# Attention in a decoder layer: woven over the turns of a scan, two heads at a time in tiles of the array

## The chip, the cores and the metric

The kernel runs on one core of a Trainium2 chip. Its engines are PE (TensorE, matrix products into PSUM), DVE (VectorE), ACT (ScalarE), POOL (GpSimd) and SP (SyncE, which issues DMAs). Each has its own instruction queue, taken in order, and they wait for each other through semaphores. PSUM has eight banks of 512 float32 columns. The metric is the device time of one execution in microseconds (us), lower is better.

## What is computed

A decoder layer on x of 4 x 512 tokens x 512 channels: causal self attention with 16 heads of 32 channels and quantised projections, then a selective state-space block (a scan over the tokens) that is driven by a second input, then a mixture of eight experts.

```python
q = _bitlinear(x, w_q).reshape(B, S, H, D).transpose(0, 2, 1, 3)   # k and v likewise; H, D = 16, 32
attn = jnp.einsum('bhsd,bhtd->bhst', q, k) / np.sqrt(D).astype(np.float32)
causal = jnp.tril(jnp.ones((S, S), dtype=bool))
attn = jnp.where(causal[None, None], attn, NEG_INF)
attn = jax.nn.softmax(attn, axis=-1)
out = jnp.einsum('bhst,bhtd->bhsd', attn, v)
...
def step(state, xs):                                 # scan over 512 tokens, 16 states for each of 512 channels
    d_t, B_t, C_t, u_t = xs
    dA = jnp.exp(d_t[..., None] * A)
    state = state * dA + (d_t * u_t)[..., None] * B_t[:, None, :]
    y_t = jnp.einsum('ben,bn->be', state, C_t)
...
x = x + _L0_attn_ref(_layernorm(x, axis=-1), L0_attn_w_q, L0_attn_w_k, L0_attn_w_v, L0_attn_w_o)
x = x + _L0_xattn_ref(ctx_1024, _layernorm(x, axis=-1), ...)
x = x + _L0_ffn_ref(_layernorm(x, axis=-1), ...)
```

## The kernel before

The program has a front (layer norm, quantising, the state-space block's input), a main loop of 16 turns, a join (output projection, gate) and the experts. The change lies in the main loop and its edges.

A turn handles one of four batches b and one of four groups g of 128 channels, and with it four attention heads (128 channels are 4 x 32) and 16 steps n of the scan, one for each state. A step is spread over the engines. ACT writes `dA`, the exponential of delta times A, into one of two banks (L696), DVE or POOL makes `dBu`, the product of delta u with B (L1283, L509; DVE_DBU says whose step it is), DVE scans along the 512 tokens (L1300), POOL multiplies the state by C (`hC`, L516), and PE adds hC into the bank of y, transposed, three steps later (`accumulate`, L940). ACT's dA for step n + 2 waits for scan n, because there are two banks. SP loads B and C rows, spread over 128 partitions, three steps ahead; the rings hold four B and eight C tiles.

Attention of the same turn is put between these by tables of steps. In step 0 PE makes Q, K and V (`bank0`, `bank1`, `bank2`), DVE scales Q and K (qf, kf), ACT makes bf16 copies and takes V. In steps 1 to 6 PE makes the scores (`scores`, L958, K = 32 rows of the array, and the causal mask, L960), DVE takes each row's maximum (L1311). In step 7 the maxima are split in two bf16 parts and transposed (mT). From step 8 on (`scores_t`, L974) S transposed is made for one head at a time and one block of 128 keys at a time in float32, with Q masked to the head's rows (qz, L720) so that all 128 rows of the array are used; the causal mask (L976) and the subtraction of the maximum (L977) are added as products, ACT takes the exponential (L733), and PE multiplies by V with the exponentials as the stationary operand (`values`, L987, 128 x 33 results: 32 channels and the sum). DVE divides by the sum (L1289, L1290) when a head is through (HEAD_STEP). The softplus that makes the next turn's delta stands in steps 4 to 7 on ACT and 7 to 13 on POOL.

Eight banks: 0 is shared by Q, dt, mT and half of the heads' results; 1 and 2 hold K, V, scores and S; 3 scores and the other heads; 4 y; 5 delta u; 6 and 7 dA.

Of the kernel before, what the change touches and what calls it, by code (L numbers as in the profile page):

```python
# [26 lines left out]
NG = 4  # L27
# [81 lines left out]
def decoder_layer(nc, x, ctx_t, w_attn_t, in_w_t, ssm_par, xp_t, dt_w_t, router_t, wg_t, wu_t, wd_t,  # L109
                  k_square, k_sel, k_shift, k_head, k_route, out):  # L110
    x_tok = x.rearrange("b (t p) c -> b p t c", p=P)
    with ExitStack() as ctx:
# [27 lines left out]
        qf = take("qf", [P, S], F32, 2 * KB)  # L140
        kf = take("kf", [P, S], F32, 2 * KB)
# [4 lines left out]
        vf = take("vf", [P, TB, HG, HD + 1], F32, 2112)  # L146
        pT = take("pT", [P, NPT, S], F32, NPT * 2 * KB)
# [5 lines left out]
        mT = take("mT", [P, S], BF16, KB)  # L153
        o = 60 * KB
# [13 lines left out]
        uy = at("uy", 88 * KB, [P, TURNS, S], F32)  # L168
# [50 lines left out]
        mhl = take("mhl", [P, TB, 2 * HG], BF16, 64)  # L219
# [14 lines left out]
        c_shift = at("c_shift", 199 * KB, [P, HG, P], F32)  # L234
# [46 lines left out]
        ps_misc, ps_sc, ps_o, ps_y, ps_du, ps_dA = bank[0], bank[1:3], [bank[0], bank[3]], bank[4], bank[5], bank[6:8]  # L281
        ps_k, ps_v, ps_max = bank[1], bank[2], bank[1:4]
# [33 lines left out]
        q16_done, k16_done, qz_done = sem("q16_done"), sem("k16_done"), sem("qz_done")  # L316
        st_ps, exp_done, pv_done, o_ev, dtw_ev = map(sem, ("st_ps", "exp_done", "pv_done", "o_ev", "dtw_ev"))
# [42 lines left out]
        def _(sp):  # L360
# [13 lines left out]
            sp.dma_start(c_shift[:], k_shift).then_inc(d_const, 16)  # L374
            sp.dma_start(headm[:], k_head).then_inc(d_const, 16)
# [202 lines left out]
        def _(act):  # L578
# [1006 lines left out]
```

## Time and profile before

| | us |
|---|---|
| median of 3 runs | 1496.79 (1492.35 to 1497.84) |
| profiled execution, its own time | 1492.56 |
| its span, first to last instruction | 1490.7 |
| front, to the first scan | 0 to 128.8 |
| the 16 turns | 128.8 to 978.4 |
| join and experts | 978.4 to 1490.7 |

| engine | busy, us | share of the span |
|---|---|---|
| PE, matmul | 1141.4 | 77% |
| PE, weight load (beside it) | 749.6 | 50% |
| DVE | 890.6 | 60% |
| POOL | 669.8 | 45% |
| ACT | 657.9 | 44% |

A share over the whole span mixes parts with different limits, so it has to be read by stretch. The granted clock is the part of TensorE's full 2.4 GHz that the throttle gave (1.00, or 0.50 for 1.2 GHz; a stretch can hold both), and a PE that is busy at half clock is busy for longer with the same work.

### The profile page before, as it was taken

The numbers are of one execution on the slowest core, as the hardware profiler recorded it, in microseconds if no ns is written. First come the engines' busy times: TensorE is split into PE (matmuls) and PEld (weight loads), VectorE is DVE, ScalarE is ACT, GpSimd is POOL, SyncE is SP. The second block draws the span as 40 slices with busy tenths as digits, with TensorE's granted clock in tenths as the row PEclk, the third lists the DMA queues.
The fourth block names the chain that finished last, engine by engine and source line by source line (L and its number), as shares of the span: only waits on it lengthen the run. The fifth ranks groups of instructions, "written<-read, shape, count | busy, mean of one in ns | idle before, by whom it ended". The sixth has DMA issues, their size and how long they took to land.

```text
span 1490.7 us, 25447 instructions
## 1 busy us (share of the span) xinstructions
PE 1141.4 (77%) x6504; PEld 749.6 (50%) x6505; DVE 890.6 (60%) x1507; ACT 657.9 (44%) x1176; POOL 669.8 (45%) x554
## 2 busy tenths in 40 slices
PE   3677897997998889799898888965640299999940
PEld 1233655665665565566566556543440166666620
DVE  5995577567557657756755765767757433333335
ACT  4565545555555454455455555433447422222200
POOL 0005775676677577567667757700006400000025
PEclk9687968978886896897689699686755599999985
DMA  9804766676776566677556667452443323323238
GB/s 344 294 8 115 157 174 155 152 169 165 149 147 168 143 160 172 157 150 167 161 135 164 168 145 157 135 211 106 144 125 120 137 74 84 84 84 83 78 104 263
DMA packets 119492, 220.24 MB, mean 148 GB/s; under 512 B 13376, under 2 KB 22080, under 8 KB 119472
## 3 DMA queue, kind: packets, MB, share of 16 engines
q1 hardware_dynamic: 106432, 188.81, 49.3%
q0 software_dynamic: 5120, 16.78, 3.5%
q10 hardware_dynamic: 7920, 14.42, 2.5%
q8 instruction: 7, 0.11, 0.0%
q14 instruction: 13, 0.11, 0.0%
HBM read 186.68 MB, written 33.29 MB: 148 GB/s over the span
## 4 chain that ended last, share of the span: by engine, by line
PE 61%; DVE 16%; issue 13%; ACT 4%; POOL 3%; DVEq 1%; DMA 1%; ACTq 1%; SPq 0%; POOLq 0%
PE bank L974 12%; PE bank L987 8%; PE bank L940 7%; PE bank L1154 5%; PE bank L1136 5%; PE bank L1137 5%; PE bank L958 4%; DVE h L1300 3%; PE bank L977 3%; PE bank L960 2%; POOL o_r L572 2%; PE bank L1037 2%; DVE mx L1311 2%; DVE dBu L1283 1%; PE bank L1124 1%
## 5 line engine op out<-in xcount | busy, mean ns | idle before, releaser
L516 POOL TENSOR_TENSOR hC<-h,Cs 128x512 f32<-128x512 f32 x256 | 324.0, 1268 | 260.8 <-DVE h L1300 256.1
L1300 DVE TENSOR_TENSOR_SCAN h<-bank,dBu 128x512 f32<-128x512 f32 x256 | 307.7, 1212 | 35.5 <-ACT bank L696 33.6
L696 ACT ACTIVATE bank<-delta,negA 128x512 f32 x256 | 177.0, 691 | 216.9 <-DVE h L1300 216.9
L974 PE MATMUL bank<-qz,kf 128*128 128x512 f32 (+3 forms) x512 | 214.5, 503 | 14.4 <-issue 14.4
L940 PE MATMUL bank<-identF,hC 128*128 128x128 f32 x1024 | 191.3, 322 | 0.0
L733 ACT ACTIVATE pT<-bank 128x512 f32<-128x512 f32 (+3 forms) x256 | 111.8, 437 | 175.2 <-PE bank L977 173.6
L987 PEld LDWEIGHTS bank<-vf,pT 128*128 128x128 f32 x1280 | 173.9, 195 | 1.3
L987 PE MATMUL bank<-vf,pT 128*128 128x33 f32 x1280 | 170.3, 266 | 0.0
L509 POOL TENSOR_TENSOR dBu<-du,Bs 128x512 f32<-128x512 f32 x128 | 162.3, 1268 | 9.7 <-POOL delta L495 3.1
L940 PEld LDWEIGHTS bank<-identF,hC 128*128 128x128 f32 x1024 | 145.6, 177 | 21.7 <-issue 21.7
L572 POOL DMA_INDIRECT o_r<-slots_y,slot x32 | 32.9, 1029 | 272.2 <-DMA slots_y<-e_y 262.7
L1311 DVE TENSOR_REDUCE mx<-bank 128x1 f32<-128x128 f32 (+3 forms) x256 | 115.4, 481 | 52.9 <-PE bank L960 51.6
L958 PE MATMUL bank<-k,q 32*128 32x128 bf16 (+3 forms) x256 | 100.4, 392 | 58.2 <-ACT k L709 41.0
L1136 PE MATMUL bank<-wg,e_xT 128*128 x468 | 140.9, 314 | 0.0
L1137 PE MATMUL bank<-wu,e_xT 128*128 x468 | 140.8, 314 | 0.0
L1289 DVE RECIPROCAL rden<-bank 128x4 f32<-128x4 f32 x64 | 11.7, 183 | 194.1 <-PE bank L987 194.1
L974 PEld LDWEIGHTS bank<-qz,kf 128*128 128x128 f32 x512 | 86.6, 208 | 21.8 <-issue 20.3
L1283 DVE TENSOR_TENSOR dBu<-bank,Bs 128x512 f32<-128x512 f32 x128 | 86.9, 679 | 17.7 <-ACT bank L685 11.5
L1154 PE MATMUL bank<-wd,e_aT 128*128 (+1 forms) x351 | 82.2, 379 | 2.1 <-DVE e_aT L1501 2.1
L977 PE MATMUL bank<-mT,shift 128*128 128x512 bf16 (+3 forms) x256 | 82.5, 322 | 0.0
L828 ACT ACTIVATE e_xT<-bank 128x512 f16<-128x512 f32 x39 | 23.3, 597 | 120.3 <-DVE e_y L1507 103.8
L1124 PE MATMUL bank<-identF,e_x 128*128 128x128 f32 x156 | 25.3, 286 | 65.9 <-issue 64.2
(211 smaller groups left out, 1780.7 us busy)
## 6 DMA issues: line engine op xcount, KB each, us to landing
Bs<-bc_rows SPq DMA_DIRECT2D x256, 256.0 KB, 4.0
Cs<-bc_rows SPq DMA_DIRECT2D x256, 256.0 KB, 4.7
slots_x<-zeros SPq DMA_DIRECT2D x1, 9984.0 KB, 35.0
e_x<-slots_x SPq DMA_DIRECT2D x39, 256.0 KB, 3.1
slots_y<-e_y ACTq DMA_DIRECT2D x39, 256.0 KB, 3.4
wg<-in_wg_t SPq DMA_DIRECT2D x8, 704.0 KB, 9.3
wu<-in_wu_t SPq DMA_DIRECT2D x8, 704.0 KB, 8.8
w_stage<-in_w_attn_t SPq DMA_DIRECT2D x4, 1024.0 KB, 9.3
```

The source lines that it names most:

```text
L509: nc.gpsimd.tensor_tensor(dBu[:, n % NDB], du[:, c], Bs[n % NBB][:], ALU.mult).then_inc(dBu_pool, 1)
L516: nc.gpsimd.tensor_tensor(hC[:, n % NHC], h[:, n % NH], Cs[n % NCC][:], ALU.mult).then_inc(hC_done, 1)
L696: nc.scalar.activation(ps_dA[(n + 2) % NDA][:], delta[:, nx % 2], ACT.Exp, scale=negA[:, nx % NG, (n + 2) % NST:(n + 2) % NST + 1]).then_i ...
L940: last = mm(ps_y[:, t * P:(t + 1) * P], hC[:, n % NHC, t * P:(t + 1) * P], identF[:], start=n == 0 and t == 0, stop=n == NST - 1, is_trans ...
L958: mm(ps_max[m % 3][:, 0:w], q16[r, qt * P:(qt + 1) * P], k16[r, 0:w], start=True, stop=False, skip_group_check=True)
L974: mm(ps_sc[i % 2][:, 0:w], kf[:, kt * P:(kt + 1) * P], qz[hh % 2][:, kt * P:S], start=True, stop=False, skip_group_check=True)
L987: last = mm(ps_o[hh % 2][:, qt * (HD + 1):(qt + 1) * (HD + 1)], pT[:, i % NPT, (qt - kt) * P:(qt - kt + 1) * P], vf[:, kt, hh], start=kt = ...
L1136: mm(bank[1 + c][:, 0:FI], xs, wg16[:, e, part, k], start=first, stop=final)
L1137: last = mm(bank[3 + c][:, 0:FI], xs, wu16[:, e, part, k], start=first, stop=final)
L1154: last = mm(bank[6 + c][:], a, wd16[0:w, e, part, f], start=f == 0 and n_term == 0, stop=f == FK - 1 and n_term == 2)
L1300: v.tensor_tensor_scan(h[:, n % NH], ps_dA[n % NDA][:], dBu[:, n % NDB], 0.0, ALU.mult, ALU.add).then_inc(scan_done, 1)
L1311: v.tensor_reduce(mx[:, qt, hh:hh + 1], ps_max[m % 3][:, 0:(qt + 1) * P], AX, ALU.max).then_inc(max_done, 1)
```

## The change

The tables of steps are new, and with them the place of nearly every attention instruction. Attention is moved over the turns: while turn t does its scan, PE and DVE make Q, K, V and the maxima of turn t + 1, and the transposed scores, the exponentials and the products with V of turn t, whose Q, K, V and mT were made one turn earlier (qf, kf, vf, mT have two slots). Turn 0's first part stands ahead of the loop, and the last turn makes a first part that nobody uses. The last three accumulates of a turn go into the next one. The loop is written out for two turns.

S transposed is made for two heads at once: each head's 32 rows of K and Q are a row tile of the array, into a bank for each head, with no masked copy of Q. P times V is turned round: V (33 columns) is stationary, the exponentials move, and two heads' results O transposed go to PSUM partitions 0 and 64 of one bank (column tiles). ACT copies them out (oT), PE transposes them back into ps_x and DVE divides, for two heads at once. Q, K, V, dt, the scores for the maxima, mT and O on its way back all use one bank, ps_x. The scores of row tiles 0 and 2 share one pass through it (a "fill" of 128 + 384 columns), 1 and 3 have one each; there are 12 fills a turn. The C ring has four tiles.

```diff
-MAX_STEP = [[m for m in range(16) if 1 + m // 3 == n] for n in range(NST)]
-AT_STEP = [[i for i in range(16) if 8 + i // 2 == n] for n in range(NST)]
-HEAD_STEP = [11, 13, 14, NST]
+FILL_STEP = {5: [0], 6: [1, 2], 7: [3], 8: [4], 10: [5, 6], 11: [7, 8], 12: [9], 13: [10], 14: [11]}
+S_STEP = {1: 0, 2: 1, 4: 2, 6: 3, 8: 4, 9: 5, 11: 6, 13: 7}
...
-NDA, NDB, NBB, NCC, NH, NHC, NPT = 2, 4, 4, 8, 4, 4, 3
+NDA, NDB, NBB, NCC, NH, NHC = 2, 4, 4, 4, 4, 4
...
+            def heads_copy(it, p):
+                act.wait_ge(pv_done, it * NPAIR + (p + 1) * TB + 2)
+                act.wait_ge(home_ps, it * 2 + p + 1)
+                for q in range(2):
+                    ins = nc.scalar.activation(oT[q * 64:q * 64 + HD + 1], ps_o[q * 64:q * 64 + HD + 1], ACT.Copy)
+                ins.then_inc(oT_done, 1)
...
+                        if n == LAG:
+                            y_out(it)
+                            attend_v(it + 1, 1 - c)
...
+                        for part in SOFT_STEP.get(n, []):
+                            softplus_mid((it + 1) % NG, it + 2, 1 - c, part)
+                        if n in OT_STEP:
+                            heads_copy(it, OT_STEP[n])
+                        if n in S_STEP:
+                            exponentials(it, S_STEP[n], c)
+                    act.wait_ge(du_done, it + 2)
+                    act.wait_ge(dBu_dve, it * NDV + 2 * NDV)
+                    nc.scalar.activation(ps_du[:], du[:, 1 - c], ACT.Copy).then_inc(dup_done, 1)
+                    attend_m(it + 1, 1 - c)
+                    heads_copy(it, 1)
...
+                        pe.wait_ge(exp_done, it * 16 + 2 * j + 2)
+                        heads = [slice((j // TB * 2 + q) * HD, (j // TB * 2 + q + 1) * HD) for q in range(2)]
+                        for q, r in enumerate(heads):
+                            mm(ps_s[q][:, 0:w], kf[r, c, kt * P:(kt + 1) * P], qf[r, c, kt * P:S],
+                               start=True, stop=False, skip_group_check=True)
+                        for q, r in enumerate(heads):
+                            mm(ps_s[q][:, 0:w], shift[r], mT[r, c, kt * P:S], start=False, stop=False, skip_group_check=True)
...
+                        pe.wait_ge(exp_done, it * 16 + 2 * j + 4)
+                        for q in range(2):
+                            last = mm(ps_o[q * 64:q * 64 + HD + 1, kt * P:S], vf[:, c, kt, j // TB * 2 + q],
+                                      pT[:, j % 2, q, 0:S - kt * P], start=kt == 0, stop=kt == TB - 1, skip_group_check=True)
...
+                        if n == 3:
+                            pe.wait_ge(v_ev, nx + 1)
+                            heads_home(it * 2 - 1)
+                        if n == 9:
+                            pe.wait_ge(max_done, nx * 16 + MAXES[5])
+                            heads_home(it * 2)
+                        for i in FILL_STEP.get(n, [])[:1]:
+                            fill(nx, i)
                         accumulate(n - LAG)
```

Three places in a turn show how the engines' rows move. A row is line, instruction, result and operands with buffer numbers, shape and count; rows of registers and semaphores (ISA, REGISTER_ALU) are left out or stand between.

On PE, before, the first head's start in step 8: S for one head and one block (L974), mask, shift, the next block, then the first products with V.

```order
L974 MATMUL bank1<-qz0_87,kf_60 128x512
L976 MATMUL bank1<-maskK_101,identB_99 128x128
L977 MATMUL bank1<-mT_70,shift_112 128x512
L974 MATMUL bank2<-qz0_87,kf_60 128x384
L976 MATMUL bank2<-maskK_101,identB_99 128x128
L977 MATMUL bank2<-mT_70,shift_112 128x384
L987 MATMUL bank0<-vf_63,pT_64 128x33 x4
```

On PE, now, steps 2 and 3: PV of block 0 for two heads (L1079), S of block 1 for two heads, V of the next turn (L995), an accumulate, PV of block 1 and O's way home (L1087).

```order
L1079 MATMUL bank3<-pT_60,vf_59 33x512 x2
L1064 MATMUL bank1<-qf_55,kf_56 128x384
L1064 MATMUL bank2<-qf_55,kf_56 128x384
L1067 MATMUL bank1<-mT_66,shift_107 128x384
L1067 MATMUL bank2<-mT_66,shift_107 128x384
L1069 MATMUL bank1<-maskK_97,identB_95 128x128
L1069 MATMUL bank2<-maskK_97,identB_95 128x128
...
L995 MATMUL bank0<-wT_88,xqT_68 128x128
...
L1079 MATMUL bank3<-pT_60,vf_59 33x384 x2
L1087 MATMUL bank0<-identF_94,oT_85 128x128 x4
```

The products of two heads stand one behind the other in bank 1 and 2, V stands behind S block 1, and O's way home behind V in the same bank 0.

On ACT, before, step 8 of a turn: the dA of two steps ahead (L696) and the exponentials of one head's two blocks (L733).

```order
L696 ACTIVATE bank6<-delta_49,negA_114 128x512
L731 REGISTER_ALU
L732 REGISTER_ALU
L733 ACTIVATE pT_64<-bank1 128x512
L731 REGISTER_ALU
L733 ACTIVATE pT_64<-bank2 128x384
```

On ACT, now, step 8: dA (L752), the last part of the softplus (L668), the two copies of O transposed (L732), the exponentials of two heads (L725), then step 9's dA.

```order
L752 ACTIVATE bank6<-delta_49,negA_109 128x512
L668 ACTIVATE delta_49<-sp_u1_63 128x512
L729 REGISTER_ALU
L730 ISA
L732 ACTIVATE oT_85<-bank3 33x512 x2
L722 REGISTER_ALU
L725 ACTIVATE pT_60<-bank1 128x512
L725 ACTIVATE pT_60<-bank2 128x512
L749 REGISTER_ALU
L752 ISA
L752 ACTIVATE bank7<-delta_49,negA_109 128x512
```

The copies of O and the softplus have come between dA and the exponentials.

On DVE, now, steps 3 and 4: a product with B (L1414), scan 3 (L1437), the division of two heads of the turn before (L1420, L1422), the next product with B and scan 4.

```order
L1414 TENSOR_TENSOR dBu_51<-bank5,Bs0_104 128x512
L1437 SCALAR_TENSOR_TENSOR h_81<-bank7,dBu_51 128x512
L1418 ISA
L1420 RECIPROCAL rden_125<-bank0 128x8
L105 ISA
L1422 ISA x2
L1422 TENSOR_TENSOR xa_93<-bank0,rden_125 128x4x32
L1422 ISA
L1422 TENSOR_TENSOR xa_93<-bank0,rden_125 128x4x32
L1413 REGISTER_ALU
L1414 TENSOR_TENSOR dBu_51<-bank5,Bs1_105 128x512
L1437 SCALAR_TENSOR_TENSOR h_81<-bank6,dBu_51 128x512
```

Before, the divisions stood one head at a time behind scans 11, 13, 14 and 15; now two heads at a time behind scans 3 and 9.

## Rows read from the trace of the kernel before

**Rows 1.** Busy time by stretch, fifteen turns; columns in the first line.

```profile
core 0: us, PE busy (x) PEld busy (x) DVE busy (x) ACT busy (x) POOL busy (x), PEclk, DMA share, GB/s
180.80:978.70 797.90, 698.01 (x4107) 476.27 (x4105) 510.09 (x781) 411.22 (x781) 536.18 (x433) 0.81 0.65 154
```

**Rows 2.** Groups by line, same stretch: busy us, mean ns | idle before.

```profile
L516 POOL TENSOR_TENSOR hC<-h,Cs 128x512 f32<-128x512 f32 x240 | 303.7, 1268 | 251.2 <-DVE h L1300 246.7 <-POOL sp_ex L489 3.2 <-PE bank L940 1.0
L1300 DVE TENSOR_TENSOR_SCAN h<-bank,dBu 128x512 f32<-128x512 f32 x240 | 288.5, 1212 | 33.6 <-ACT bank L696 31.6 <-POOL hC L516 1.9
L696 ACT ACTIVATE bank<-delta,negA 128x512 f32 x240 | 165.9, 691 | 203.5 <-DVE h L1300 203.5
L1283 DVE TENSOR_TENSOR dBu<-bank,Bs 128x512 f32<-128x512 f32 x120 | 81.5, 679 | 6.2 <-issue 6.2
L720 ACT ACTIVATE qz<-qf,headm 128x512 f32<-128x512 f32 x60 | 42.4, 706 | 0.0
L1311 DVE TENSOR_REDUCE mx<-bank 128x1 f32<-128x512 f32 x60 | 40.5, 675 | 1.8 <-PE bank L960 1.8
L733 ACT ACTIVATE pT<-bank 128x512 f32<-128x512 f32 x60 | 35.8, 597 | 54.4 <-PE bank L977 54.4
L1290 DVE TENSOR_TENSOR xa<-bank,rden 128x128 f32 x60 | 17.5, 292 | 15.5 <-DVE rden L1289 15.5
L1311 DVE TENSOR_REDUCE mx<-bank 128x1 f32<-128x128 f32 x60 | 16.7, 279 | 14.6 <-PE bank L960 14.6
L733 ACT ACTIVATE pT<-bank 128x128 f32<-128x128 f32 x60 | 16.6, 277 | 37.3 <-PE bank L977 37.3
L1289 DVE RECIPROCAL rden<-bank 128x4 f32<-128x4 f32 x60 | 11.0, 183 | 182.0 <-PE bank L987 182.0
L740 ACT ACTIVATE uy<-bank 128x512 f32 x16 | 9.6, 597 | 19.9 <-PE bank L940 19.9
```

**Rows 3.** Timeline, a turn's start: start us, us, engine, line (Q, V, V's copies).

```profile
233.79 1.03 PE L1007 MATMUL bank<-xqT,wT 128*128 x4
235.52 1.38 PE L1017 MATMUL bank<-wT,xqT 128*128 x16
239.11 1.11 ACT L712 ACTIVATE vf<-bank,dqv 128x128 f32<-128x128 f32 x4
```

**Rows 4.** Timeline of PE in a turn's second half.

```profile
266.66 1.02 PE L974 MATMUL bank<-qz,kf 128*128 128x512 f32 x2
267.52 0.22 PE L976 MATMUL bank<-maskK,identB 128*128 128x128 bf16 x1
267.57 0.38 PE L977 MATMUL bank<-mT,shift 128*128 128x512 bf16 x1
...
268.88 0.97 PE L987 MATMUL bank<-vf,pT 128*128 128x33 f32 x8
269.69 0.64 PE L940 MATMUL bank<-identF,hC 128*128 128x128 f32 x4
```

**Rows 5.** Timeline, a mask and the next scores, DVE's maxima behind them.

```profile
249.35 0.23 PE L960 MATMUL bank<-maskQ,identB 128*128 128x128 bf16 x1
249.51 0.33 PE L958 MATMUL bank<-k,q 32*128 32x384 bf16 x1
...
249.61 1.59 DVE L1311 TENSOR_REDUCE mx<-bank 128x1 f32<-128x256 f32 x3 [0.94 <-PE bank L960]
```

**Rows 6.** Busy time by stretch of 3 us, columns as in rows 1.

```profile
288.00:291.00 3.00, 0.80 (x9) 0.52 (x6) 2.71 (x4) 2.27 (x4) 1.39 (x2) 1.00 0.75 145
300.00:303.00 3.00, 3.00 (x12) 1.54 (x10) 1.34 (x3) 2.22 (x4) 1.52 (x2) 0.50 0.64 197
318.00:321.00 3.00, 3.00 (x26) 2.61 (x25) 1.13 (x1) 1.55 (x4) 2.78 (x3) 1.00 0.36 120
```

**Rows 7.** Timeline at both edges of the loop.

```profile
123.03 0.60 ACT L613 ACTIVATE xd<-bank 112x512 f32<-112x512 f32 x1 [1.69 <-PE bank L893]
...
978.40 2.29 DVE L1338 TENSOR_REDUCE amax<-xa 128x4 f32<-128x2048 f32 x1 [0.16 <-DVE xa L1290]
```

**Rows 8.** DMA issues of B: count, KB each, us to landing.

```profile
Bs<-bc_rows SPq DMA_DIRECT2D x256, 256.0 KB, 4.0
```

More of the change, by code:

```diff
@@ new lines, in project_v, with fill @@
+            def project_v(t):
+                pe.wait_ge(k_ev, t + 1)
+                for u in range(TB):
+                    for k in range(KT):
+                        last = mm(ps_x[:, u * P:(u + 1) * P], xqT[:, k, bass.ds(t % TURNS // NG * S + u * P, P)],
+                                  wT[:, 2, k, bass.ds(t % NG * P, P)], start=k == 0, stop=k == KT - 1)
+                last.then_inc(v_ps, 1)
+            def fill(t, i):
+                hh, qts = FILLS[i]
+                if i == 5:
+                    pe.wait_ge(home_ev, t * 2)
+                if i == 0:
+                    pe.wait_ge(q16_done, t + 1)
+                    pe.wait_ge(k16_done, t + 1)
+                    pe.wait_ge(v_ev, t + 1)
+                    pe.wait_ge(dt_abs, t + 1)
+                    pe.wait_ge(dt_relu, t + 1)
+                else:
+                    pe.wait_ge(max_done, t * 16 + MAXES[i])
+                r = slice(hh * HD, (hh + 1) * HD)
+                at_col = 0
+                for qt in qts:
@@ L1039, in _, with max_t @@
[L1039 to L1044 removed]
+                    last = mm(ps_x[:, at_col + w - P:at_col + w], identB[:], maskQ[:], start=False, stop=True,
+                              skip_group_check=True)
+                    at_col += w
+                last.then_inc(s_ps, 1)
+            def max_t(t):
+                pe.wait_ge(mhl_done, t + 1)
+                for u in range(TB):
+                    last = nc.tensor.transpose(ps_x.bitcast(BF16)[:, u * P:(u + 1) * P],
+                                               mhl[:, u].rearrange("p h d -> p (h d)"), identB[:])
+                last.then_inc(mT_ps, 1)
@@ new lines, in _ @@
+            pe.wait_ge(oT_done, TURNS * 2 + 1)
+            pe.wait_ge(mT_ev, TURNS + 1)
+            for t in range(TB):
+                last = nc.tensor.transpose(ps_x[:, t * P:(t + 1) * P], oT[:, t * P:(t + 1) * P], identF[:])
+            last.then_inc(home_ps, 1)
+            for n in range(NST - LAG, NST):
+                pe.wait_ge(hC_done, (TURNS - 1) * NST + n + 1 + NCC)
+                for t in range(TB):
+                    last = mm(ps_y[:, t * P:(t + 1) * P], hC[:, n % NHC, t * P:(t + 1) * P], identF[:],
+                              start=False, stop=n == NST - 1, is_transpose=True, skip_group_check=True)
+                last.then_inc(y_acc, 1)
@@ new lines, in _ @@
+            own.ended(TURNS // 2)
+            dve.wait_ge(home_ps, TURNS * 2 + 1)
+            po = ps_x.rearrange("p (t q d) -> p q t d", q=2, d=64)
+            own.link(v.reciprocal(rden[:, 2:4], po[:, :, :, HD]))
+            for q in range(2):
+                ins = v.tensor_tensor(xa[:, (NB - 1) * TB:NB * TB, (NG - 1) * P + (2 + q) * HD:(NG - 1) * P + (3 + q) * HD], po[:, q, :, 0:HD],
+                                      rden[:, 2 + q, :, None].broadcast_to([P, TB, HD]), ALU.mult)
+            ins.then_inc(home_ev, 1)
```

474 lines of the change are left out of this document (250 added, 224 removed).

## The prediction

> **What bounds the kernel now.** I read the views in this order: busy time by stretch, the groups inside the turns, the timeline of one turn, the clock. The sixteen turns fill the middle of the span. From 180.80 to 978.70 us there are fifteen of them [rows 1], so one takes 797.9/15 = 53.2 us. In it PE is busy 698.0/15 = 46.5 us, POOL 35.7, DVE 34.0, ACT 27.4. No engine but PE is near the turn's length, and PE's figure counts products that ran at half clock: the mean granted clock is 0.81.
>
> The turn has two halves. In the first (steps 0 to 7) Q, K, V and the row maxima are made; in the second (8 to 15) PE makes the transposed scores and the products with V. The scan goes along in both, one a step, and it waits for other things: ACT's next exponential of delta waits 203.5 us in all for a scan to end, POOL's product with C 246.7 us, and DVE stands 182.0 us at the reciprocals of the heads until PE's products with V are through [rows 2]. In the second half PE runs gapless: the stretch from 266.66 to 269.69 [rows 4] is the two wider of a head's four blocks, with products with V between them. So the first half is limited by hand-overs, the second by PE.
>
> **The change, part by part.** Three things count: what PE does for a head pair, what stands in each engine's queue in which order, and what the loop needs ahead and behind it.
>
> *PE's work.* A float32 product goes out as two instructions; over 512 columns they take 0.86 us from the start of the first to the next instruction (266.66 to 267.52) at full clock [rows 4], 0.43 each. Two heads in two row tiles (or column tiles) would cost 4 x 0.43 if nothing overlaps and 2 x 0.43 if all does. No row has two tiles side by side, so these are the ends. Instructions start in order in [rows 4], and both of head one stand ahead of head two's; only its second can lie beside head two's first. I take three of four, 1.3 us at 512 columns, and keep both ends for the range. A change between a 32-row tile and the full array shows in [rows 5]: the 128-column mask between two products of K and Q takes 0.16 us to the next start, where the same mask between full products takes 0.05 [rows 4]. So 0.1 us a change; each block of S and each of PV has two: 16 blocks x 0.2 = 3.2 us a turn. Against that, S saves a quarter (some 2.2 us) and its shift half (1.1), PV drops from about 0.1 us for each of 80 instructions (0.81 for the eight of 268.88, [rows 4]) = 8.0 to 6.4, and taking O back costs eight transposes, 1.0. Sum: -2.2 - 1.1 + 3.2 - 1.6 + 1.0 = -0.7 us a turn. In PE's sum the change is next to nothing.
>
> The Trainium skill (TensorE: Matmul & The Clock Gate, Part 3, on packing small matmuls) says that matmuls on different tiles start about 4 ns apart and overlap, but start and end in program order. No run here shows it yet. By its speed-up the pair would cost two of four; by its order rule, three.
>
> *The queues.* All work that used four banks (Q, K, V, dt, maxima, the way home of O, the maxima's transpose) now goes through one bank, ps_x, one after the other, and it is woven between the scans in each engine's fixed order. I followed one turn by what waits for what. Durations are [rows 2, 3, 4]: scan 1.2; exponential of delta 0.7, with 0.2 before it 0.9; a product with B 0.7; ACT over 512 columns 0.6; a pair of exponentials 1.2 at 512 columns, 0.55 at 128, between by width; a maximum 0.28 to 0.68; Q or K 1.0, V 1.4, V's copies 1.1; a block of S 1.8 at 512 columns to 0.65 at 128, of PV 1.5 to 0.5; four transposes 0.65 (0.5 in a row); a fill of scores 0.45 to 0.85. A hand-over is 0.1, an estimate: the mask ends at 249.58, DVE starts at 249.61 [rows 5], ACT takes longer.
>
> (a) From the split of the maxima to scan 4: last scan 1.2, delta 0.9, du copy 0.6, maxima copy 0.6, Q 1.1, its scaling 0.75, scan 1.2, delta 0.9, dt weights 0.3, q16 0.6, exponentials 1.2, PV block 0 1.6, S block 1 1.4, V 1.4, accumulate 0.6, y copy 0.65, V copies 1.1, O home 0.65, its division 1.0 (0.18 + 2 x 0.29 and a wait), product with B 0.6. Sum 18.35. DVE stands in step 3 at the division, and scan 4 is queued behind it; ACT and POOL wait for that scan.
> (b) Scan 4 to the end of scan 6: scan 1.2, delta 0.9, exponentials 0.8, delta 0.7, softplus over dt's bank 1.35, fill 0 0.95, then on PE accumulate, S block 3 and fill 1 1.55, maximum 0.45, scan 1.2. Sum 9.1; dt must be read before the bank takes scores.
> (c) To the end of scan 8: delta 0.9, softplus 0.6, exponentials 0.55, PV 0.55, fill 0.85, maxima 0.8, B 0.6, scan 1.2. Sum 6.05.
> (d) To the end of scan 10: delta 0.9, softplus 0.6, two copies of O 1.2, exponentials 1.2, PV 1.6, S 1.4, home 0.5, accumulate 0.5, PV 1.25, fill 0.6, maximum 0.6, scan 1.2. Sum 11.55. Here PE has nothing to do for over 3 us while ACT copies O.
> (e) To the next split: maxima 0.75, B 0.6, maximum 0.4, scan 1.2; delta 0.9, exponentials 0.8, PV 0.85, fill 0.8, maxima 0.85, scan 1.2; delta 0.9, exponentials 0.55, PV 0.5, fill 0.5, maximum 0.7, split 0.95. Sum 12.45.
>
> Total 57.5 us at full clock, of which PE holds 18.5. The old turn took 53.2 with the slow clock in it.
>
> *The clock.* From 288 to 291 PE was busy 0.80 of 3 us, then the clock fell; at 300 to 303 it is 0.50 (1.2 GHz) although PE is busy throughout, and at 318 it is back at 1.00 (2.4 GHz) in the dense part [rows 6]. The new turn has such thin stretches at its start, in (b) and in (d), and no dense half. With PE's part doubled the chain is 57.5 + 16.7 = 74 us. I take the old mean, 0.81, which is 38% of the time at half clock: the chain goes at 0.62 + 0.38 x 57.5/74 = 0.915 of its pace, so 62.8 us. With full overlap of pairs the path loses 2.3 us (55.2, and 69.6 at half clock), so 59.9. The middle is 61 us.
>
> *Ahead and behind.* Turn 0's Q, K, V and twelve fills now stand in front of the loop. PE starts them when ACT's copy ends, 123.63 [rows 7]; Q, K and V with their copies take 6.4 us, a head's three fills with their maxima 3.8 (4.9 at half clock), so 15 to 19.5, the split 0.95: 146 to 150.5. After the last turn's split come scan, copies, the last home and division, some 6 us. So the loop ends at about 154 + 16 turns, where it ended at 978.40 [rows 7]. The rest to the end is 1490.7 - 978.4 = 512.3, and the run's own time is 1.9 above its span: T = 668 + 16 x turn. No gain is left from 51.5 us a turn on.
>
> *At no cost.* The four masked copies of Q (0.706 each [rows 2]) leave ACT, which idles; two copies of O and the new wait take their place. The constants' loads lay at the start. C's ring falls from 8 to 4, so each B load on SP is queued behind a C load that waits for a product with C four steps back; B lands in 4.0 us [rows 8], and there are over 7 us to its use at 3.5 us a step. At a shorter turn that cover thins.
>
> **The rivals.** (1) *PE-bound, faster.* If the queues slip past each other as a pipeline should, PE never waits and its 46.5 us are the turn: 668 + 744 = 1412. For it: nothing else is busy over 36 us. Against: the path in (a) and (d). It decides if waits add under 5 us a turn to PE's busy time. (2) *Full overlap at full clock:* 55.2 us, 1551, and with a hand-over error of 3 us on the turn no change. (3) *No overlap at all,* so that the change does not do what it says on PE: the path gains 2.3 us over three of four (59.8, 78.8 at half clock), 65.8 with the clock mix: 1721. (4) *Half clock throughout:* 74 us, 1852.
>
> **How the numbers follow.** The forecast is 668 + 16 x 61 = 1644 us, slower by a tenth; the profiled execution, 1492.56, stands 0.3% under the median of 1496.79, which I do not correct for. Chances: forecast with its neighbours, 1540 to 1700, 0.56; rival 1 0.15; rival 2 0.13, of which 0.05 within 0.5% of no change and 0.01 faster; rival 3 0.08; rival 4 0.08. A measurement of this kernel tells about 0.5% from no change. Faster 0.16, same 0.05, slower 0.79. For 8 in 10 the range leaves out rival 4 and most of rival 1: 1470 to 1750.
>
> **What would show it.** The spacing of the last-accumulate copies in the new loop gives the turn: about 61 us, not 46. The waits should show DVE long at the reciprocal in steps 3 and 9, ACT at the exponentials, PE in step 9 for ACT, and POOL idle more than now. The granted clock in the turns should be 0.8 or less. For the pairs: one block of S at 512 columns should take some 1.3 us for its four instructions at full clock. I am wrong if the scans run at an even pace of 3 us or less, which would mean that some hand-over of (a) or (d) overlaps, or if the clock stays at 1.00.

## The result, and the profile after

The changed kernel takes 1656.29 us (1642.11 to 1659.22) beside 1494.97 us for the kernel before: a ratio of 1.107, 95% interval 1.102 to 1.112. The forecast was 1644, slower by a tenth. The profiled execution took 1656.91 us, its span is 1655.1.

The last-accumulate copies (ACT, line 739) start at 158.02 and for the last time at 1089.7, fifteen turns: 62.1 us each, where a turn took 53.2 [rows 1]. Fourteen of them as one stretch, with the header of its columns:

```profile
core 0: us, PE busy (x) PEld busy (x) DVE busy (x) ACT busy (x) POOL busy (x), PEclk, DMA share, GB/s
158.02:1029.26 871.24, 686.70 (x3278) 330.30 (x3276) 479.16 (x700) 365.20 (x729) 502.29 (x407) 0.68 0.54 134
```

PE is busy 686.70/14 = 49.0 us a turn, 2.5 more than before, but at a granted clock of 0.68 where it was 0.81. Busy time times clock, an estimate from these two rows, falls from 37.7 to 33.3 us a turn: there is less work on PE, done more slowly. No engine fills its turn. The groups of the same stretch (busy us, mean ns | idle before and what ended it) answer to [rows 2]:

```profile
L516 POOL TENSOR_TENSOR hC<-h,Cs 128x512 f32<-128x512 f32 x225 | 285.7, 1270 | 350.8 <-DVE h L1437 270.8 <-PE bank L1052 79.9
L1437 DVE TENSOR_TENSOR_SCAN h<-bank,dBu 128x512 f32<-128x512 f32 x224 | 268.9, 1211 | 0.0
L752 ACT ACTIVATE bank<-delta,negA 128x512 f32<-128x512 f32 x224 | 154.8, 691 | 407.5 <-DVE h L1437 407.3
L1388 DVE TENSOR_REDUCE mx<-bank 128x1 f32<-128x128 f32 x224 | 104.2, 486 | 160.2 <-PE bank L1018 159.4
L1420 DVE RECIPROCAL rden<-bank 128x8 f32<-128x8 f32 x28 | 5.8, 208 | 157.4 <-PE bank L1087 157.4
L1079 PE MATMUL bank<-pT,vf 128*33 128x384 f32 (+1 forms) x450 | 119.0, 619 | 96.3 <-ACT pT L725 96.3
```

ACT and POOL wait for the scan, 29 and 19 us a turn. The scan itself waits for nothing: DVE stands one place earlier in its queue, at a maximum (11.4 us a turn) or at a division (11.2). PE waits for ACT's exponentials (6.9). One turn as a timeline, from the split of the maxima on:

```profile
579.25 2.34 DVE L1437 TENSOR_TENSOR_SCAN h<-bank,dBu 128x512 f32<-128x512 f32 x2
582.81 1.89 PE L980 MATMUL bank<-xqT,wT 128*128 x4 [2.85 <-ACT mT L701]
596.66 0.21 DVE L1420 RECIPROCAL rden<-bank 128x8 f32<-128x8 f32 x1 [4.13 <-PE bank L1087]
598.36 2.33 DVE L1437 TENSOR_TENSOR_SCAN h<-bank,dBu 128x512 f32<-128x512 f32 x2
601.54 0.68 ACT L658 ACTIVATE du<-bank,par 128x512 f32<-128x512 f32 x1
603.06 0.21 PE L1016 MATMUL bank<-k,q 32*128 32x128 bf16 x1 [1.34 <-ACT sp_ab L659]
605.91 1.21 DVE L1437 TENSOR_TENSOR_SCAN h<-bank,dBu 128x512 f32<-128x512 f32 x1
611.99 1.21 DVE L1437 TENSOR_TENSOR_SCAN h<-bank,dBu 128x512 f32<-128x512 f32 x1
625.66 1.21 DVE L1437 TENSOR_TENSOR_SCAN h<-bank,dBu 128x512 f32<-128x512 f32 x1
639.71 0.23 DVE L1395 TENSOR_TENSOR mhl<-mx,mhl 128x16 bf16<-128x16 f32 x1
```

These are the ends of the segments of the prediction: (a) 579.25 to scan 4 at 598.36, (b) to the end of scan 6, (c) of scan 8, (d) of scan 10, (e) of the next split. They measure 19.1, 8.8, 6.1, 13.7 and 13.1 us against 18.35, 9.1, 6.05, 11.55 and 12.45. The forecast's lengths are at full clock; the measured ones ran at a granted clock of 0.78, 0.87, 0.50, 0.56 and 0.61. Here are (c) and (d), with the columns above:

```profile
607.12:613.20 6.08, 4.27 (x17) 1.89 (x18) 4.30 (x7) 2.81 (x6) 3.57 (x3) 0.50 0.47 130
613.20:626.90 13.70, 12.30 (x50) 5.24 (x48) 5.30 (x11) 4.96 (x9) 4.99 (x4) 0.56 0.27 97
```

### The profile page after: what moved, and what is told of

The parts are those of the page before. It is cut to its first block, busy times and chain, and to the rows that moved or that the text cites. A ratio compares the mean times of both kernels' runs of the same rounds, so it can differ in the third digit from the quotient of the medians.

```text
span 1655.1 us, 24301 instructions
## 1 busy us (share of the span) xinstructions
PE 1186.8 (72%) x5940; PEld 623.1 (38%) x5941; DVE 906.2 (55%) x1502; ACT 640.5 (39%) x1184; POOL 671.1 (41%) x554
## 4 chain that ended last, share of the span: by engine, by line
PE 46%; DVE 20%; issue 16%; ACT 11%; POOL 3%; DMA 1%; DVEq 1%; ACTq 1%; SPq 0%; POOLq 0%
DVE h L1437 7%; PE bank L1079 6%; PE bank L1064 5%; PE bank L1247 5%; PE bank L1229 4%; PE bank L1230 4%; PE bank L1016 4%; ACT pT L725 3%; PE bank L1052 3%; PE bank L1018 2%; POOL o_r L572 2%; DVE mx L1388 2%; PE bank L980 2%; PE bank L1087 1%; PE bank L987 1%
## 5 line engine op out<-in xcount | busy, mean ns | idle before, releaser
L752 ACT ACTIVATE bank<-delta,negA 128x512 f32<-128x512 f32 x256 | 176.9, 691 | 466.7 <-DVE h L1437 466.4
L1437 DVE TENSOR_TENSOR_SCAN h<-bank,dBu 128x512 f32<-128x512 f32 x256 | 307.4, 1211 | 0.1
L1388 DVE TENSOR_REDUCE mx<-bank 128x1 f32<-128x128 f32 (+3 forms) x272 | 126.5, 486 | 197.5 <-PE bank L1018 196.6
L1052 PE MATMUL bank<-identF,hC 128*128 128x128 f32 x1024 | 226.3, 368 | 0.0
L1079 PE MATMUL bank<-pT,vf 128*33 128x256 f32 (+3 forms) x512 | 134.4, 616 | 110.1 <-ACT pT L725 110.1
L1052 PEld LDWEIGHTS bank<-identF,hC 128*128 128x128 f32 x1024 | 168.2, 195 | 16.0 <-issue 15.8
L1064 PE MATMUL bank<-qf,kf 32*128 32x256 f32 (+3 forms) x512 | 147.5, 663 | 0.0
L725 ACT ACTIVATE pT<-bank 128x512 f32<-128x512 f32 (+3 forms) x256 | 96.7, 428 | 99.8 <-PE bank L1069 99.4
L1420 DVE RECIPROCAL rden<-bank 128x8 f32<-128x8 f32 x32 | 6.6, 208 | 176.4 <-PE bank L1087 176.4
L1414 DVE TENSOR_TENSOR dBu<-bank,Bs 128x512 f32<-128x512 f32 x128 | 87.0, 680 | 4.8 <-DMA Bs<-bc_rows 4.8
L1064 PEld LDWEIGHTS bank<-qf,kf 32*128 32x128 f32 x512 | 51.8, 246 | 73.2 <-issue 72.1
L1079 PEld LDWEIGHTS bank<-pT,vf 128*33 128x33 f32 x512 | 22.8, 132 | 144.7 <-ACT pT L725 93.3
L1018 PE MATMUL bank<-maskQ,identB 128*128 128x128 bf16 x272 | 72.2, 265 | 0.0
```

The costliest lines, as they stand in the source:

```text
L752: nc.scalar.activation(ps_dA[(n + 2) % NDA][:], delta[:, c if n < NST - 2 else 1 - c], ACT.Exp, scale=negA[:, nx % NG, (n + 2) % NST:(n + ...
L1052: last = mm(ps_y[:, t * P:(t + 1) * P], hC[:, n % NHC, t * P:(t + 1) * P], identF[:], start=n == 0 and t == 0, stop=n % NST == NST - 1, is ...
L1064: mm(ps_s[q][:, 0:w], kf[r, c, kt * P:(kt + 1) * P], qf[r, c, kt * P:S], start=True, stop=False, skip_group_check=True)
L1079: last = mm(ps_o[q * 64:q * 64 + HD + 1, kt * P:S], vf[:, c, kt, j // TB * 2 + q], pT[:, j % 2, q, 0:S - kt * P], start=kt == 0, stop=kt = ...
L1388: v.tensor_reduce(mx[:, qt, hh:hh + 1], ps_x[:, at_col:at_col + w], AX, ALU.max).then_inc(max_done, 1)
L1437: v.tensor_tensor_scan(h[:, n % NH], ps_dA[n % NDA][:], dBu[:, n % NDB], 0.0, ALU.mult, ALU.add).then_inc(scan_done, 1)
```

## Experiments

Two theories. **Hand-overs:** each engine takes its queue in order, so a wait at one place of a queue blocks what stands behind it; the chain of these waits sets the turn, and order alone can shorten it. **PE's work:** PE, busy 49 us a turn at a low clock, sets it. Each measured time stands beside its ratio to the kernel before, run on the same chip, with a 95% interval (the kernel before took 1491.7 to 1493.6 us there); a turn is the spacing of the last-accumulate copies.

### Divisions one scan later

```diff
-                        if n == 3:
+                        if n == 4:
                             heads_out(it * 2 - 1, 1, (it + TURNS - 1) % TURNS)
-                        if n == 9:
+                        if n == 10:
                             heads_out(it * 2, 0, it)
```

Both stand ahead of the step's last maximum, and the first maximum of step 10 stands behind scan 10.

> The changed kernel with one edit on DVE: the two divisions of the heads stand one scan later in its queue (behind scan 4 instead of scan 3, behind scan 10 instead of scan 9, there also ahead of the first maximum). No work is added or removed. Hand-over theory (the chain through the engines' fixed orders sets the turn): scan 4 starts near 593.5 on the clock of the turn that began at 579.25 instead of 598.36, softplus reads dt's bank right behind the product instead of 2.4 us later, scan 10 fills the wait ahead of the home-coming heads, some 0.6 to 1.2 us more; together 2.9 to 3.6 us a turn off 62.2, so 46 to 58 us off 1656: about 1600 to 1610. Rival (PE's work at the low clock sets the turn): PE's work is the same, so 1650 to 1660.

Measured 1607.55 us, 1.079 (1.077 to 1.081), 58.7 us a turn: 49 us less, within the 46 to 58 that were expected. In the turn whose split ends at 551.60, scan 4 no longer stands behind the division (timeline of DVE):

```profile
566.04 1.21 DVE L1437 TENSOR_TENSOR_SCAN h<-bank,dBu 128x512 f32<-128x512 f32 x1
568.82 0.21 DVE L1420 RECIPROCAL rden<-bank 128x8 f32<-128x8 f32 x1 [1.56 <-PE bank L1087]
```

Scan 4 starts 14.4 us into the turn instead of 19.1. PE's products are the same, and PE is busy 46.7 of the 58.7 us, so its work alone does not set the turn. The granted clock in the turns is 0.71, where it was 0.68, so part of the 49 us is products that ran faster; how much was not tried.

### ACT's copies first

```diff
-OT_STEP = {8: 0}
+OT_STEP = {7: 0}
...
+                        if n == NST - 1:
+                            attend_m(it + 1, 1 - c)
```

> The changed kernel with two edits on ACT's order: the copy of the transposed maxima stands ahead of the exponential of delta and of the du copy in step 15 (Q waits for it), and the two copies of O stand one step earlier, in step 7 instead of step 8 (the first product with V of the second head pair waits for them). No work is added or removed. Hand-over theory: Q starts 1.3 to 1.8 us earlier, the block of PV and with it the home-coming heads 1.2 us earlier, 2.4 to 3.0 us a turn, 38 to 48 us: about 1608 to 1618. Rival (PE's work sets the turn): 1650 to 1660.

Measured 1593.91 us, 1.069 (1.065 to 1.072), 58.0 us a turn: 4.1 less, more than the 2.4 to 3.0 expected. One reason is in PE's timeline: Q starts 1.5 us behind scan 15 (550.32), where it was 3.6, and it ran at full clock, 1.03 us where the row at 582.81 has 1.89.

```profile
551.84 1.03 PE L981 MATMUL bank<-xqT,wT 128*128 x4 [1.03 <-ACT mT L701]
```

### Work added in PE's wait

```diff
                             max_t(nx)
+                            pe.wait_ge(exp_done, it * 16 + 18)
+                            for q in range(6):
+                                mm(ps_s[q % 2][:], identB[:], xqT[:, q % KT, 0:S], start=True, stop=True)
```

> The changed kernel with work added on PE alone: six more products of 512 bf16 columns in each turn, behind the transposes of the maxima and ahead of Q, where PE now stands idle 2.85 us for ACT's copy; they write into the banks of the transposed scores, which the next block overwrites, so the result is unchanged. By the four products of Q (1.89 us at half clock, 1.0 at full) they take 2.8 us at half clock and 1.5 at full. Rival (PE's work sets the turn): each turn grows by 1.5 to 2.8 us, 1680 to 1700. Hand-over theory: they fit into the wait, no growth; if PE's clock stands higher behind them, Q, K and the first block of S get shorter by up to 2.5 us a turn, so 1616 to 1660, with the granted clock over 0.68 in the turns if it does.

Measured 1622.14 us, 1.087 (1.084 to 1.090), 59.6 us a turn: more work on PE, 34 us less. The wait ahead of Q in stretches of 3 us, the changed kernel first (its Q at 582.81), then this run (its Q at 565.71):

```profile
581.00:584.00 3.00, 1.19 (x3) 0.51 (x4) 0.59 (x1) 2.99 (x6) 2.14 (x3) 0.50 1.08 148
584.00:587.00 3.00, 2.69 (x9) 1.40 (x8) 1.88 (x2) 0.79 (x2) 2.48 (x3) 0.50 0.69 135
```

```profile
563.00:566.00 3.00, 1.23 (x7) 0.40 (x5) 1.49 (x2) 2.40 (x5) 2.49 (x2) 1.00 1.02 159
566.00:569.00 3.00, 2.27 (x14) 1.21 (x14) 1.90 (x3) 1.70 (x3) 2.53 (x3) 1.00 1.00 154
```

With products in the wait the clock is at 1.00 (2.4 GHz) behind it, without them at 0.50 (1.2 GHz). It was not the products that brought it up in this turn. They start at 562.48 (L1127), and the clock rose just ahead of them: 0.70 over the three microseconds from 560 is 1.8 us at half clock and the rest at full; in the changed kernel it was at 0.50 ahead of the wait too (the changed kernel first):

```profile
578.00:581.00 3.00, 1.66 (x9) 1.00 (x8) 2.93 (x5) 0.31 (x1) 1.41 (x2) 0.50 0.96 128
```

```profile
560.00:563.00 3.00, 2.72 (x17) 2.09 (x17) 2.63 (x4) 0.57 (x1) 1.87 (x2) 0.70 0.84 134
```

```profile
562.48 1.46 PE L1127 MATMUL bank<-xqT,identB 128*128 128x512 bf16 x6
```

What the run shows is the sum: work added on PE alone, a clock of 0.72 in the turns where it was 0.68, and less time. So the clock is a term of its own.

### The two heads' products apart

```diff
                             mm(ps_s[q][:, 0:w], kf[r, c, kt * P:(kt + 1) * P], qf[r, c, kt * P:S],
                                start=True, stop=False, skip_group_check=True)
-                        for q, r in enumerate(heads):
                             mm(ps_s[q][:, 0:w], shift[r], mT[r, c, kt * P:S], start=False, stop=False, skip_group_check=True)
```

> The changed kernel with one edit on PE: in a block of transposed scores head one's product and its shift are issued first, then head two's, where now the two products stand next to each other. Same instructions, other order. It measures the step of the forecast that took a pair of heads at three of four passes, where the trace shows the passes of two heads starting 6 ns apart and a 512-column block at half clock taking 1.87 us. If the pair saves by standing next to each other, the passes of head two now start behind head one's shift: a 512-column block takes some 3.5 us at half clock, the eight blocks of a turn 4.3 us more at full clock and up to 8 at half. Hand-over theory: some half of that lies on the chain, 2 to 4 us a turn, 1690 to 1720. Rival (PE's work sets the turn): 5 to 6 us a turn, 1735 to 1755. If the order of issue does not matter to the overlap: no change, 1650 to 1660.

Measured 1652.97 us, 1.106 (1.103 to 1.110): no change. A block of S of 512 columns at half clock, first in the changed kernel, then here (products, shifts, masks):

```profile
611.47 2.08 PE L1064 MATMUL bank<-qf,kf 32*128 32x512 f32 x4
613.34 0.64 PE L1067 MATMUL bank<-mT,shift 32*128 32x512 bf16 x2
613.91 0.39 PE L1069 MATMUL bank<-maskK,identB 128*128 128x128 bf16 x2
```

```profile
617.05 2.08 PE L1064 MATMUL bank<-qf,kf 32*128 32x512 f32 x4
618.91 0.64 PE L1066 MATMUL bank<-mT,shift 32*128 32x512 bf16 x2
619.48 0.39 PE L1068 MATMUL bank<-maskK,identB 128*128 128x128 bf16 x2
```

The products take 1.87 and 1.86 us to the shifts. In the program of this run head one's shift stands ahead of head two's product; in the trace all four product instructions still start ahead of both shifts. As these rows read, each row tile goes through its own instructions beside the other's. At full clock the same products took 0.96 us (568.87 to 569.83) in the run with added work, against 0.86 for one head on all 128 rows [rows 4], and the whole block 1.40 (to 570.27):

```profile
568.87 1.13 PE L1064 MATMUL bank<-qf,kf 32*128 32x512 f32 x4
569.83 0.38 PE L1067 MATMUL bank<-mT,shift 32*128 32x512 bf16 x2
570.15 0.28 PE L1069 MATMUL bank<-maskK,identB 128*128 128x128 bf16 x2
570.27 0.61 PE L1052 MATMUL bank<-identF,hC 128*128 128x128 f32 x4
```

### Both orders, and added work again

The two edits of order together:

> The two edits of order together, DVE's (the divisions behind scans 4 and 10) and ACT's (copy of the maxima first in step 15, copies of O in step 7). If the two hand-overs are links of one chain, the gains add: 62.2 - 3.5 - 4.2 = 54.5 us a turn, 1656 - 49 - 62 = 1545. If they share a wait, less: 1560 to 1590. If PE's own work now sets the turn: about 49 us of busy time a turn remain, so this limit would not show yet.

Measured 1547.24 us, 1.037 (1.035 to 1.039), 54.8 us a turn, 109 us under the changed kernel: the gains add. Two thirds of the loss went by order alone, with the clock in the turns up from 0.68 to 0.72.

With four added products in what is left of the wait ahead of Q:

> Both edits of order, and four more products of 512 columns on PE between the transposes of the maxima and Q, as in the run with six (1622, 34 under the changed kernel, at a granted clock of 0.747). The wait they lie in is now only some 1.3 us, the four take 1.0 us at full clock and 1.9 at half. If work in a wait holds the clock up and Q, K and S after it run faster: 1 to 2 us a turn under the run with both orders, so 16 to 32 us less. If the six products gained by something else than the clock, or the wait is too short: the same or up to 15 us more.

Measured 1551.79 us, 1.039 (1.036 to 1.041), not told apart from the run without. It misses the 16 to 32 us expected from the clock. The profiled execution's clock rose from 0.747 to 0.769; whether the time of the products themselves took that gain back was not tried.

### A second bank, and what it cost

DVE's products with B read du from SBUF, which frees its PSUM bank:

```diff
-                        v.tensor_tensor(dBu[:, n % NDB], ps_du[:], Bs[n % NBB][:], ALU.mult).then_inc(dBu_dve, 1)
+                        v.tensor_tensor(dBu[:, n % NDB], du[:, c], Bs[n % NBB][:], ALU.mult).then_inc(dBu_dve, 1)
...
+                ps_i = ps_f[i % 2]
...
-FILL_STEP = {5: [0], 6: [1, 2], 7: [3], 8: [4], 10: [5, 6], 11: [7, 8], 12: [9], 13: [10], 14: [11]}
+FILL_STEP = {5: [0], 6: [1, 2], 7: [3], 8: [4], 9: [5], 11: [6], 12: [7, 8], 13: [9, 10], 14: [11]}
```

> Both edits of order, and the chain through the one bank taken apart: DVE's products with B read du from SBUF, the copy of du into PSUM is gone, and its bank is a second one for Q, V, the way home of the second head pair and every other fill (Q, V, O of pair two, fills 1, 3, 5, 7, 9, 11 in one; K, dt, O of pair one, the even fills, the maxima's transpose in the other). dt stands in step 2, its softplus begins in step 4; fills one a step where there were two. Same arithmetic. Hand-over theory: DVE's waits for fills (147 us in 800, 11 us a turn) and for the heads' way home (144, 11 us a turn) shrink by more than half, so 54.5 less 4 to 8: 46 to 51 us a turn, 1405 to 1485, under the kernel before. Rival one (PE's busy time of 49 us is the floor): 51 to 53, 1485 to 1515. Rival two (B and C, 8.4 MB a turn through a ring of four, set the pace): 52 to 55, 1500 to 1550, with DVE and POOL waiting for B over 3 us a turn.

Measured 1556.42 us, 1.042 (1.039 to 1.045), 56.4 us a turn, slower than all three cases. The first reason is DVE's product with B (minimum, median and maximum ns; the run with both orders first, then this one). The timeline of this run shows beside what the long ones stand:

```profile
L1415 DVE TENSOR_TENSOR dBu<-bank,Bs x128: 661/680/693, 154.8 to 1015.6; 128x512 f32<-128x512 f32 x128
```

```profile
L1412 DVE TENSOR_TENSOR dBu<-du,Bs x128: 657/1111/1779, 142.7 to 1024.6; 128x512 f32<-128x512 f32 x128
```

```profile
585.00 4.31 POOL L517 TENSOR_TENSOR hC<-h,Cs 128x512 f32<-128x512 f32 x3
585.58 1.24 DVE L1412 TENSOR_TENSOR dBu<-du,Bs 128x512 f32<-128x512 f32 x1
592.07 0.69 DVE L1412 TENSOR_TENSOR dBu<-du,Bs 128x512 f32<-128x512 f32 x1 [1.08 <-DMA Bs<-bc_rows]
```

Beside POOL's products it takes 1.24 us, with POOL idle 0.69; the three of POOL take 4.31 us here, 1.44 each, where one takes 1.27 [rows 2]. The Trainium skill (SBUF — State Buffer, Summary: rules for kernel authors) says that of a DVE instruction with two SBUF inputs and a POOL instruction that reads SBUF the second to issue waits until the first has finished. These rows agree in that both sides get longer, by some 0.5 us. That price was then measured by itself, in the kernel with both orders:

> The kernel with both orders (1547), and only DVE's products with B changed: they read du from SBUF where the copy in PSUM stands in the other kernels (the copy is still made). It measures what the two-bank kernel paid for its second bank. In that one these products took 0.66 to 1.78 us, in the middle 1.11, against 0.66 to 0.69 from PSUM, 128 of them in the loop. If they lie on the path, eight a turn at 0.34 us more: 2.7 us a turn, 1547 + 43 = 1590. If the scan does not wait for DVE, half of that or less: 1550 to 1570. If they cost nothing on the path: 1545 to 1550.

Measured 1583.16 us, 1.061 (1.059 to 1.063): 36 us, near the case in which it lies on the path. If the price is the same there, what else the two-bank kernel changed had gained some 27 us, and this lost 36. The second reason: DVE still waited 119 us in 600 for fills, since fill and maximum stood in the same step; the next kernel changes that.

Four added products in the two-bank kernel:

> The kernel with two banks, and four more products of 512 columns on PE behind Q and ahead of K, where PE would wait for the copy of the maxima. If the granted clock is still under 0.85 without them, and work in a wait lifts it: 0.5 to 1.5 us a turn less than without, 8 to 24 us. If PE's work is the limit by now: 1.0 to 1.9 us a turn more, 16 to 30 us.

Measured 1544.83 us, 1.035 (1.032 to 1.038), 12 us less, as the first case has it, with the profiled execution's clock at 0.744 where it was 0.736.

### Maxima one step later

```diff
+MAX_STEP = {6: [0], 7: [1, 2], 8: [3], 9: [4], 10: [5], 11: [6], 12: [7], 13: [8], 14: [9, 10], 15: [11]}
...
-                        for i in FILL_STEP.get(n, [])[-1:]:
+                        for i in MAX_STEP.get(n, []) if n < NST - 1 else []:
                             maxima(it + 1, i)
```

> The kernel with two banks (1556, some 55.6 us a turn), in other order only: DVE takes each maximum one step after PE has made its fill, behind the next scan, and the divisions one scan later still; the product for dt stands behind the accumulate of step 2, so that the copy of the last accumulate and the copies of V need not wait for it. In the two-bank run DVE still waited 119 us in 600 (11 us a turn) for fills, since fill and maximum stood in the same step, and 52 for the way home. Hand-over theory: these waits go, and the next one in line is PE for the exponentials (100 in 600, 9 us a turn) or PE itself, busy 82 of 100 us: 46 to 51 us a turn, 1405 to 1485, under the kernel before. Rival one (DVE's products with B, which take 0.66 to 1.78 us now that du comes from SBUF beside POOL's products, hold the scan): 53 to 56, 1515 to 1565. Rival two (PE's work at the clock it has, about 46 us a turn): 1405 with PE busy over 95 of 100 us.

Fills 6 and 7 also come one step earlier, and the two banks change places from fill 6 on.

Measured 1467.43 us, 0.984 (0.982 to 0.985), 50.4 us a turn: under the kernel before. PE is now busy 90 of 100 us, at a mean clock of 0.70. In stretches of 2 us around PE's first long wait in a turn:

```profile
514.00:516.00 2.00, 2.00 (x14) 0.74 (x11) 2.00 (x4) 0.46 (x2) 1.69 (x3) 1.00 0.56 200
516.00:518.00 2.00, 0.08 (x1) 0.00 (x0) 2.00 (x3) 1.95 (x4) 2.00 (x2) 0.89 0.80 287
518.00:520.00 2.00, 1.49 (x4) 0.20 (x4) 2.00 (x4) 1.07 (x2) 1.75 (x2) 0.50 0.78 210
530.00:532.00 2.00, 2.00 (x12) 1.13 (x12) 1.40 (x3) 1.24 (x3) 2.00 (x3) 0.50 0.13 49
540.00:542.00 2.00, 2.00 (x12) 1.52 (x11) 1.93 (x5) 0.50 (x2) 0.27 (x1) 0.63 0.98 152
```

PE waits 2.42 us for a pair of exponentials that stands in ACT's queue behind other work; the clock falls to 0.50 and is back only at 540 to 542, though PE is busy in every stretch from 520 on. Behind a wait of 2.4 us some twenty us of work ran at half clock.

### PE's two long waits filled

```diff
+                        if n in (1, 8):
+                            exponentials(it, S_STEP[n], c)
...
+                        if n == 2:
+                            project_v(nx)
+                        if n == 9:
+                            fill(nx, 5)
                         if n in PV_STEP:
```

> The kernel with two banks and later maxima (1467, 50.4 us a turn), in other order at the two places where PE still stands idle, 2.42 us at 516 to 518.5 and 2.74 us at 545.6 to 548.4, both times for a pair of exponentials of 512 columns that stands in ACT's queue behind other work, and both times with the granted clock at 1.00 ahead of the wait and at 0.50 for the 20 us behind it (520 to 540). In steps 1 and 8 ACT now takes that pair first, and PE makes V ahead of the first product with V (step 2) and a fill ahead of the fifth (step 9). Clock theory: without the two waits the clock stays at 1.00 for most of the turn; PE's 45 us at a mean of 0.70 become some 35, POOL is busy 37.4 us a turn, so 40 to 47 us a turn, 1310 to 1420, granted clock over 0.85 in the turns. If the waits only cost their own length: 5 us a turn less at most where both are on the path, 46 to 49, 1405 to 1450, clock near 0.70. If PE's work was not the limit: 1455 to 1470.

Measured 1414.13 us, 0.944 (0.938 to 0.949), 47.2 us a turn, clock 0.81 in the turns. That is the fastest, 80 us under the kernel before. The time lies in both of the first two ranges, at the upper end of the clock theory's, and the clock between them. It stays at 1.00 behind the two places (414 to 422, 432 to 446 us), but falls now behind the waits of step 3, and again from 447 on, to 0.50 until 460 (timeline of PE, then two stretches of 2 us):

```profile
422.03 0.84 PE L1080 MATMUL bank<-pT,vf 128*33 128x384 f32 x4 [1.26 <-ACT pT L724]
424.36 1.09 PE L1053 MATMUL bank<-identF,hC 128*128 128x128 f32 x4 [1.49 <-ACT uy L738]
```

```profile
420.00:422.00 2.00, 0.77 (x2) 0.00 (x0) 1.35 (x2) 1.98 (x4) 1.12 (x1) 1.00 1.07 162
424.00:426.00 2.00, 1.64 (x8) 1.25 (x10) 1.57 (x2) 1.25 (x5) 0.14 (x1) 0.50 1.03 156
```

The next five waits were taken on in the same way (exponentials and the accumulate copy earlier, a division one scan earlier, Q ahead of the maxima's transpose):

> The run before (1414, 46.6 us a turn) with order changed at the places where PE is now idle: 1.0 to 1.3 us for the second pair of exponentials (now first in ACT's step 2), 1.5 for the copy of the last accumulate (now first in step 3), 1.2 for the division of the first head pair (DVE takes it one scan earlier), 1.3 for the maximum of fill 9 (fill and maximum one step earlier), 1.6 for the split of the maxima (Q of the next turn is made in that wait). Together some 6.5 us a turn; behind the first two the granted clock is at 0.50 for 6 to 8 us. Clock theory: the waits go and the clock stays up longer, 3 to 6 us a turn less, 1320 to 1365, granted clock over 0.85. If the waits cost only their own length where they lie on the path: 1 to 3 us, 1365 to 1400. If POOL and DVE (80 of 100 us busy) and the loads of B (DVE and POOL wait 7 us a turn for them) are the limit by now: 1400 to 1420.

Measured 1472.18 us (1445.2 to 1479.65), 0.988 (0.983 to 0.993): slower than the run before it, outside every case; the profile is of the fastest execution, 1445.2. A new wait of 2.37 us stands in step 5, behind others, and the clock falls there:

```profile
446.00:448.00 2.00, 1.28 (x13) 1.11 (x12) 1.62 (x2) 0.92 (x4) 0.31 (x1) 1.00 0.88 139
448.00:450.00 2.00, 0.51 (x5) 0.27 (x3) 1.51 (x4) 1.59 (x3) 0.07 (x1) 1.00 0.95 266
450.00:452.00 2.00, 1.12 (x6) 0.34 (x6) 1.18 (x3) 1.41 (x4) 2.00 (x2) 0.78 0.78 293
454.00:456.00 2.00, 2.00 (x14) 1.11 (x12) 1.33 (x2) 1.12 (x4) 2.00 (x2) 0.50 0.79 229
```

Which of the five edits opened it was not tried.

## Why the prediction came out

**Right: what sets the turn.** The new queues do not slip past each other. The waits named (DVE at the divisions in steps 3 and 9, PE for ACT's exponentials, POOL idle for 26 us a turn where it was 17) are the ones in the rows, and the undoing of two links by order alone gave back 109 of the 161 us lost, with the same products on PE. Rival 1, PE-bound, falls with that; rivals 2 to 4 missed the time. Four segments of five are within 0.8 us and (d) is 2.1 long, but this is less than it seems: the sums are at full clock, and the segments ran at 0.50 to 0.87. The clock error, which makes them longer, and the ones below, which make them shorter, meet in each of them.

**Right: the edges.** The split ahead of the loop ends at 145.3 (forecast 146 to 150.5, so just early), and T less 16 turns is 1656.9 - 993.8 = 663 against 668; over all kernels run here it lies between 653 and 671.

**Wrong in size, twice, and the two nearly cancel.** The step "I take three of four, 1.3 us at 512 columns" was mis-sized: two of four is what a pair costs, 0.96 us at full clock, 1.87 at half. The prediction's ground, that head two's instructions start behind both of head one's, is what the run with the products apart refutes. The Trainium skill's order rule (TensorE: Matmul & The Clock Gate, Part 3), named beside that step, does not hold across the tiles here; its speed-up does. The other step is "I take the old mean, 0.81": in the turns it was 0.68. By the prediction's own formula 0.68 is 64% of the time at half clock, and its lengths with full overlap, 55.2 and 69.6, give 0.36 + 0.64 x 55.2/69.6 = 0.87 of the pace, 63.6 us; with its own two terms it had 62.8, then 61 as the middle. The measured turn is 62.1. A turn within 2% of the forecast was luck in part: an overlap that was better and a clock that was worse than taken.

**Two smaller terms.** "In PE's sum the change is next to nothing" (-0.7 us a turn) is too small a gain: the estimate in the section on the result gives 4.4 us less. The better overlap would give about that by the forecast's own figures, another quarter of S (2.2 us) and of PV (2.1). A block of S of 512 columns, taken at 1.8, is 0.96 + 0.32 + 0.12 = 1.40 us at full clock; how much of that is the changes between tile and full array, taken at 0.2 a block, the rows do not separate. And the chain is said to hold 18.5 us of PE, but 16.7 are doubled for the half clock; 18.5 would give 63.4 in place of 62.8.

**Nearly right: at no cost.** Q's masked copies are gone; what that was worth was not measured. B's cover did thin: from 300 to 1100 us POOL waits 17.0 us for B, 1.3 us a turn, in the changed kernel, and more as the turn shortens. From 300 to 800 us in the fastest kernel, 10.6 turns, POOL waits 37.0 us and DVE 41.3:

```profile
L1417 DVE TENSOR_TENSOR dBu<-du,Bs 128x512 f32<-128x512 f32 x84 | 92.0, 1096 | 41.5 <-DMA Bs<-bc_rows 41.3
```

How much of it lies on the path was not tried.

**What was lost, in all.** 109 us lay in two blocked hand-overs on DVE and two on ACT, and in what the clock gained with them. The one bank's chain of fills and maxima and the slow clock behind PE's waits hold the rest and more: taking both on, in three kernels, gave another 133 us (1547 to 1414). How these 133 divide between waits and clock stays open, since every edit moved both.

## What to carry to other kernels

Before work of two stages is woven together, write down for each engine what stands behind every wait in its queue; here two scans behind two divisions cost some 3 us a turn. A maximum, a copy or a division can stand one step behind what feeds it, so that its engine does not arrive first and block what is queued behind. Where PE waits ahead of dense work, fill the wait with products that are due anyway, see in the granted clock whether it held, and look again for the next wait.

## What the hardware showed that was not expected

- Two row tiles run their instructions side by side even where the program puts the second head's product behind the first head's shift (1.87 and 1.86 us for the products).
- A product of 512 columns on DVE takes 0.66 to 0.69 us with one operand in PSUM, up to 1.78 with both in SBUF; beside POOL's products 1.24, with POOL idle 0.69. In the kernel with both orders that cost 36 us.
- Behind a wait of 2.42 us the clock stayed at 0.50 from 518 to 540 us, with PE busy in every stretch from 520 on. In another kernel six products in a wait of 2.85 us went with a clock that stayed at 1.00 across it, and the kernel was 34 us faster.
